# First layer's experts through routed slots, and the causal mask of its maxima as matmuls

### Which function is being tuned?

```python
# layer 0, attention: 16 heads, causal softmax
scores = jnp.einsum('bhtd,bhsd->bhts', q3, k3) * scale + q_on_dir[..., :, None] * k_on_dir[..., None, :]
scores = jnp.where(causal, scores, -jnp.inf)
attn = jax.nn.softmax(scores, axis=-1)
# layer 0, experts: B*S = 4096 tokens, D = 256, E = 4, H = 512
g = jax.nn.softmax(jnp.einsum('bsd,ed->bse', h_norm, router_w), axis=-1)
top2_w, top2_idx = jax.lax.top_k(g, 2)
top2_w = top2_w / (jnp.sum(top2_w, axis=-1, keepdims=True) + EPS_GATE)
hid = jax.nn.relu(layer_norm(jnp.einsum('bsd,edh->bseh', h, w1), ln_g, ln_b))
expert_out = jnp.einsum('bseh,ehd->bsed', hid, w2)
top2_out = jnp.take_along_axis(expert_out, idx, axis=-2)
out = layer_norm(jnp.sum(top2_out * top2_w[..., None], axis=-2), on_g, on_b)
```

### What does the change do?

Tokens are sorted by expert into slots of 128 rows: `S0` = 2 x 32 + 4 - 1 = 67 slots, each of one expert, written by indirect DMA into a zeroed scratch tensor. Each slot is loaded, transposed and taken through the expert, whose weights (w1, w2, norms) are loaded per slot at an index read from a register; the outputs are stored, and when all are there each tile gathers its two rows per token and mixes them. In layer 0 the mask of the maxima is added in PSUM by a matmul of the identity with a mask. SyncE's steps become a lane of the planner; the planner's `delay` is replaced by these lanes. The expert weights are no longer loaded in prep0, which now stores xn in rows in place of its transpose, fills the slots with zeros and turns the norms' gains. The diff is cut to its core.

```diff
+        self.S0 = 2 * self.TILES + self.E0 - 1
...
+            sp.wait_ge(zero_set, 1)
+            fill_slots(sp, d["xs0"], keep["zeros"], filled)
...
-                sp.wait_ge(xnT_ready, GT * it + GT)
+                sp.wait_ge(xn_ready, GT * it + GT)
                 apart(sp, tick)
-                sp.dma_start(d["xnT0"].rearrange("k p t -> p k t")[:, :, bass.ds(it * TOK, TOK)],
-                             xnT[:].rearrange("p k t j -> p k (t j)")).then_inc(rows_stored, 16)
+                sp.dma_start(d["xn0"].rearrange("(n p) c -> p n c", p=P)[:, bass.ds(it * GT, GT), :], xn[:])\
+                    .then_inc(xn_stored, 16)
...
+            sp.wait_ge(filled, 16 * FILLS)
+            sp.wait_ge(keep["w_in0"], 16 * (2 * S.E0 + 2))
+            for e in range(S.E0):
+                sp.dma_start(d["lnT"][e], keep["ln"][:, e].rearrange("p n k -> p (n k)")).then_inc(ln_turned, 16)
+            sp.wait_ge(ln_turned, 16 * S.E0)
+            sp.wait_ge(rows_stored, 1 + 16 * S.G)
+            sp.wait_ge(xn_stored, 1 + 16 * S.G)
...
+                dve.wait_ge(xn_stored, 1 + 16 * it)
...
+        c.link(nc.vector.tensor_scalar(pick[:], big[1][:], 1.5, None, ALU.is_lt))
...
+def fill_slots(sp, slots, zeros, filled):
+
+    rows = slots.rearrange("(n p) c -> p n c", p=P)
+    count = rows.shape[1]
+    for n in range(FILLS):
+        part = slice(count * n // FILLS, count * (n + 1) // FILLS)
+        sp.dma_start(rows[:, part, :], zeros[:].unsqueeze(1).broadcast_to([P, part.stop - part.start, zeros.shape[1]]))\
+            .then_inc(filled, 16)
...
+MASK_ON_PE = {0: True, 1: False}
+LATEST = {0: 0.86, 1: 1.0}
+ROWS_RING = 4
+SLOT_RING = 4
+WEIGHT_RING = 3
...
+                        put("pe", "peaks", ("peaks", (u, g, t, j, c, k)), w / 2400 + 0.06 * (masked and c == g), after, ("peaks", k))
+                        put("dve", "peak", ("peak", (u, g, t, j, c, k)), w / 960 + 0.155 + 0.17 * (not masked and c == g), [("peaks", k)], ("peak", k))
...
+def route_lanes(S, put, slots):
+    done = lambda name, n: [(name, n)] if n >= 0 else []
+    put("pe", "route", ("route", ()), 0.7, [], ("counted",))
+    put("dve", "route", ("route", ()), 9.0, [("counted",)], ("routed",))
+    for n in range(S.TILES):
+        put("sp", "row", ("row", (n,)), 0.6, done("scattered", n - ROWS_RING), ("row", n), lands=2.5)
+        put("pool", "scatter", ("scatter", (n,)), 2.6, [("routed",), ("row", n)], ("scattered", n), lands=2.5)
+    for n in range(slots):
+        put("sp", "fetch", ("fetch", (n,)), 3.0, [("routed",)] + done("out", n - WEIGHT_RING), ("fetch", n), lands=5.0)
+        put("sp", "slot", ("slot", (n,)), 0.6, [("scattered", S.TILES - 1)] + done("turn_x", n - SLOT_RING), ("slot", n), lands=2.5)
...
+def combine_lanes0(S, put):
+    done = lambda name, n: [(name, n)] if n >= 0 else []
+    for t in range(S.TILES):
+        put("pool", "gather", ("gather", (t,)), 2.6, [("slot stored", S.S0 - 1)] + done("mixed", t - 2), ("gathered", t), lands=2.5)
+        put("dve", "mix", ("mix", (t,)), 0.9, [("gathered", t)] + done("normed", t - GT), ("mixed", t))
+        put("dve", "out_stats", ("out_stats", (t,)), 0.85, [("mixed", t)] + done("normed", t - 1), ("varied", t))
+        put("pool", "out_rstd", ("out_rstd", (t,)), 0.6, [("varied", t)], ("out_rstd", t))
+        put("dve", "out_norm", ("out_norm", (t,)), 0.41, [("out_rstd", t)] + done("stored_ff", t - 1), ("normed", t))
+        put("pool", "gain", ("gain", (t,)), 1.5, [("normed", t)], ("gained", t))
+        put("sp", "store_ff", ("store_ff", (t,)), 0.5, [("gained", t)], ("stored_ff", t), lands=2.0)
...
+                limit = min(share(name) for name in ("scores", "peaks") if share(name) < 0.9999 or name == "scores")
+                limit = AHEAD + limit / LATEST[self.layer]
...
-    w1, w2, ln, ong, w_in = (keep[name] for name in ("w1", "w2", "ln", "ong", "w_in0"))
-    for e in range(w1.shape[2]):
-        sp.dma_start(w1[:, :, e, :], a["L0_ffn_w1"][e].rearrange("(k p) f -> p k f", p=P)).then_inc(w_in, 16)
-        sp.dma_start(w2[:, e], a["L0_ffn_w2"][e].rearrange("(k p) c -> p k c", p=P)).then_inc(w_in, 16)
+    ln, ong, w_in = (keep[name] for name in ("ln", "ong", "w_in0"))
...
+    def count(self, nc, pe, bank, counted):
+
+        N = self.S.TILES * self.E
+        pick = self.pick[:].rearrange("p n e -> p (n e)")
+        pe.wait_ge(self.tables, 4)
+        nc.tensor.matmul(bank[:, 0:N], self.tri[:], pick, start=True, stop=True)
+        nc.tensor.matmul(bank[:, N:2 * N], self.ones[:], pick, start=True, stop=True).then_inc(counted, 1)
...
+    def place(self, nc, dve, c, bank, routed):
+
+        NT, E, N = self.S.TILES, self.E, self.S.TILES * self.E
+        flat = lambda t: t[:].rearrange("p n e -> p (n e)")
+        own, total = bank[:, 0:N], bank[:, N:2 * N]
+        dve.wait_ge(self.tables, 4)
+        c.step(nc.vector.tensor_copy(self.tile[:], self.number[:]))
+        c.link(nc.vector.tensor_copy(flat(self.sums[0]), total))
...
+        last.then_inc(routed, 1)
...
+            w1 = [sb(f"w1_{n}", [P, KC, S.F0]) for n in range(WEIGHT_RING)]
+            w2 = [sb(f"w2_{n}", [P, PARTS, C]) for n in range(WEIGHT_RING)]
+            ln = [sb(f"ln_{n}", [P, 2, PARTS]) for n in range(WEIGHT_RING)]
+            route = Route(S, pool, S.E0, S.S0, keep["gate0"], keep["pick0"])
+            slot_x = [sb(f"slot_x{n}", [P, C]) for n in range(SLOT_RING)]
+            slot_y = [sb(f"slot_y{n}", [P, C]) for n in range(2)]
+            row_x = [sb(f"row_x{n}", [P, C]) for n in range(ROWS_RING)]
+            pair_y = [sb(f"pair_y{n}", [P, 2, C]) for n in range(2)]
...
+                elif kind == "row":
+                    n, = args
+                    ring = n % ROWS_RING
+                    if n >= ROWS_RING:
+                        sp.wait_ge(scattered[ring], 32 * (n // ROWS_RING))
                         apart(sp, tick)
-                        load_rows(u + 1, g)
-                elif kind == "out_norm":
-                    t, = args
-                    sp.wait_ge(fo_done, t + 1)
+                    sp.dma_start(row_x[ring][:], d["xn0"][n * P:(n + 1) * P, :]).then_inc(row_in[ring], 16)
+                elif kind == "fetch":
+                    n, = args
+                    ring = n % WEIGHT_RING
+                    if n == 0:
+                        sp.wait_ge(routed, 1)
+                    else:
+                        apart(sp, tick)
+                    if n >= WEIGHT_RING:
+                        wait_full(sp, ("slot taken", n - WEIGHT_RING))
+                        apart(sp, tick)
+                    e = sp.value_load(route.expert[0:1, n:n + 1], min_val=0, max_val=S.E0 - 1)
+                    sp.dma_start(w1[ring][:], a["L0_ffn_w1"][bass.ds(e, 1)].rearrange("o (k p) f -> p (o k) f", p=P))\
+                        .then_inc(weights_in[ring], 16)
+                    sp.dma_start(w2[ring][:], a["L0_ffn_w2"][bass.ds(e, 1)].rearrange("o (k p) c -> p (o k) c", p=P))\
+                        .then_inc(weights_in[ring], 16)
+                    sp.dma_start(ln[ring][:].rearrange("p n k -> p (n k)"), d["lnT"][bass.ds(e, 1)].rearrange("o p n -> p (o n)"))\
+                        .then_inc(weights_in[ring], 16)
+                elif kind == "slot":
+                    n, = args
+                    ring = n % SLOT_RING
+                    if n == 0:
+                        for r in range(ROWS_RING):
+                            sp.wait_ge(scattered[r], 32 * (S.TILES // ROWS_RING))
+                            apart(sp, tick)
+                    if n >= SLOT_RING:
+                        wait_full(sp, ("x taken", n - SLOT_RING))
+                        apart(sp, tick)
+                    sp.dma_start(slot_x[ring][:], d["xs0"][n * P:(n + 1) * P, :]).then_inc(slot_in[ring], 16)
...
+                    sp.dma_start(d["ys0"][n * P:(n + 1) * P, :], slot_y[n % 2][:]).then_inc(slot_stored[n % 2], 16)
...
+                elif kind == "scatter":
+                    n, = args
+                    ring = n % ROWS_RING
+                    pool_e.wait_ge(routed, 1)
+                    pool_e.wait_ge(row_in[ring], 16 * (n // ROWS_RING + 1))
+                    for j in range(2):
+                        at = bass.IndirectOffsetOnAxis(ap=route.slot[:, n, j:j + 1], axis=0)
+                        nc.gpsimd.indirect_dma_start(d["xs0"], at, row_x[ring][:], None).then_inc(scattered[ring], 16)
+                elif kind == "gather":
+                    t, = args
+                    if t == 0:
+                        for par in range(2):
+                            pool_e.wait_ge(slot_stored[par], 16 * ((S.S0 + 1 - par) // 2))
+                    if t >= 2:
+                        pool_e.wait_ge(mixed, t - 1)
+                    for j in range(2):
+                        at = bass.IndirectOffsetOnAxis(ap=route.slot[:, t, j:j + 1], axis=0)
```

(97 more changed lines are left out.)

235 lines of the change are left out of this document (150 added, 85 removed).

### What does the profiler show before the change?

One profiled execution on the slowest core, in us unless ns is written; L12 is line 12 of the kernel. 1 busy time (PEld: TensorE's weight loads), 2 busy tenths in 40 slices (PEclk: granted clock), 3 DMA queues, 4 the chain that ended last, 5 costly groups with the idle time before them and its releaser, 6 DMA issues. The chain is left out here.

```text
span 3248.7 us, 50191 instructions
## 1 busy us (share of the span) xinstructions
PE 2943.9 (91%) x17405; PEld 1507.9 (46%) x17652; DVE 2534.4 (78%) x6214; ACT 1620.0 (50%) x3428; POOL 498.9 (15%) x714
## 2 busy tenths in 40 slices
PE   5578999999999999999683899999999999999799
PEld 3333454454444454444352344444444444444388
DVE  6879888787978796863387888788878887878366
ACT  2332666565566565667332245555555555555411
POOL 3310111111111111111212000000000000000154
PEclk8787999999999999999897999999999999999999
DMA  6540010101010101000586504040404040400164
GB/s 231 191 127 9 10 43 9 44 9 45 9 43 11 43 11 41 8 7 8 186 278 162 69 2 57 9 62 4 62 4 64 13 54 15 51 9 6 46 195 140
DMA packets 255682, 193.89 MB, mean 60 GB/s; under 512 B 131025, under 2 KB 229362, under 8 KB 254418
## 3 DMA queue, kind: packets, MB, share of 16 engines
q1 hardware_dynamic: 254562, 188.81, 24.1%
q0 software_dynamic: 880, 1.98, 0.2%
HBM read 111.04 MB, written 79.69 MB: 59 GB/s over the span
## 5 line engine op out<-in xcount | busy, mean ns | idle before, releaser
L996 ACT ACTIVATE layer_probs<-layer_score 128x512 f32<-128x512 f32 (+3 forms) x2560 | 1263.5, 534 | 1112.0 <-PE layer_score L1170 874.6
L1036 DVE TENSOR_REDUCE layer_peaks<-layer_max 128x1 f32<-128x512 f32 x1536 | 976.7, 682 | 80.2 <-PE layer_max L1202 45.4
L1202 PE MATMUL layer_max<-layer_KZ,layer_QT 128*128 128x512 bf16 (+3 forms) x2417 | 771.3, 353 | 118.9 <-DMA layer_KZ<-kp 48.0
L1170 PE MATMUL layer_score<-layer_QT,layer_KZ 128*128 128x512 bf16 (+3 forms) x2456 | 761.4, 348 | 41.1 <-ACT layer_probs L996 23.0
L1039 DVE CUSTOM_DVE_ANT_0 layer_max<-layer_max,layer_reach 128x128 f32<-128x128 f32 (+3 forms) x1024 | 482.8, 511 | 100.1 <-PE layer_max L1202 93.7
L1183 PE MATMUL layer_sums<-layer_probs,layer_V 128*32 128x512 f32 (+3 forms) x5120 | 548.9, 536 | 2.2 <-POOL layer_probs L968 1.4
L1202 PEld LDWEIGHTS layer_max<-layer_KZ,layer_QT 128*128 128x128 bf16 x2560 | 236.1, 98 | 570.7 <-issue 203.7
L1170 PEld LDWEIGHTS layer_score<-layer_QT,layer_KZ 128*128 128x128 bf16 x2560 | 243.7, 98 | 404.2 <-ACT layer_probs L996 206.5
L968 POOL TENSOR_SCALAR_AFFINE_SELECT layer_probs<-layer_probs 128x512 f32<-128x512 f32 x256 | 163.1, 637 | 1566.8 <-ACT layer_probs L996 1566.6
L1253 PE MATMUL layer_work<-w,layer_hT 128*128 128x256 f32 x1024 | 300.7, 386 | 4.0 <-ACT layer_probs L996 0.9
L1234 PE MATMUL layer_work<-w,layer_XT 128*128 128x512 f32 x512 | 264.7, 601 | 2.5 <-DMA layer_XT<-xnT 2.3
(11 more groups left out here) (232 smaller groups left out, 2710.0 us busy)
## 6 DMA issues: line engine op xcount, KB each, us to landing
layer_QT<-qp SPq DMA_DIRECT2D x48, 256.0 KB, 13.9
layer_KZ<-kp SPq DMA_DIRECT2D x48, 256.0 KB, 15.4
va<-prep_va SPq DMA_DIRECT2D x8, 1024.0 KB, 3.9
layer_XT<-xnT SPq DMA_DIRECT2D x16, 512.0 KB, 4.3
layer_V<-va SPq DMA_DIRECT2D x8, 1024.0 KB, 8.7
y<-layer_y SPq DMA_DIRECT2D x64, 128.0 KB, 1.9
qp<-mid_part SPq DMA_DIRECT2D x8, 768.0 KB, 3.7
kp<-mid_part SPq DMA_DIRECT2D x8, 768.0 KB, 5.6
```

Of the source, the lines that this page charges most:

```text
L996: nc.scalar.activation(probs[:, m // 4 % QUADS, j, q0:TOK], score_b[m % SCORE_BANKS][:, q0:TOK], ACT.Exp)\
L1036: nc.vector.tensor_reduce(peaks[:, 4 * t + j, ch:ch + 1], max_b[k % MAX_BANKS][:], AX_X, ALU.max)\
L1170: nc.tensor.matmul(dst[:, q0:TOK], keys, queries, start=True, stop=True).then_inc(score_full, 1)
L1202: nc.tensor.matmul(dst[:, 0:w], queries, keys, start=True, stop=True).then_inc(peak_full, 1)
```

### How fast was the old version?

| | |
|---|---|
| median of 3 runs | 3258.0 us (3255.38 to 3259.32) |
| profiled execution: time, span | 3250.47 us, 3248.7 us |
| TensorE matmul busy | 2943.9 us, 91% |
| VectorE busy | 2534.4 us, 78% |
| ScalarE busy | 1620.0 us, 50% |
| GpSimd busy | 498.9 us, 15% |
| DMA, mean | 60 GB/s |
| granted TensorE clock, mean | 0.964 |

### What did the forecast say?

The prediction took TensorE to bound the first layer's stage (387.5 of 400 us busy). 170 us gained less 75 given back made 95 us, about 3160 us; it named 3155 us, between 3070 and 3240, faster by over 0.2% at 0.86.

### Did it help?

The kernel now needs 1.8% less time.

The changed kernel took 3196.97 us in the median of four runs (3192.89 to 3200.01), against 3256.69 us before: a ratio of 0.9817, 95% interval 0.98 to 0.9834. It is about 60 us faster. The profiled execution took 3200.01 us, its span is 3198.2 us.

A forecast was written before the change was run, and what follows sets the result against it.

The forecast's parts named there:

- main mechanism: First layer's stage: TensorE is the limit, and evaluating 67 slots instead of 128 tile-expert pairs takes net 170 us off the path.
- first stage: Stage before the first layer, DMA at 0.63: gains 8.8 MB of zeros, loses 4 MB of weights, 10 us longer.
- 67 slots with their transposes in place of 128 evaluations: First layer's stage, TensorE: 61/128 of 480 us goes, minus 230; 134 token transposes add some 20 us.
- the mask of the maxima as matmuls: First layer's stage: TensorE gains 512 small mask products, estimated at 0.08 us each or 40 us.
- start of the stage, until tokens are scattered: First layer's stage: attention runs alone for an estimated 120 us, VectorE nearly as loaded as TensorE; 20 us lost.
- gather and mix at the end: First layer's stage: 32 steps of perhaps 5 us after all slots are stored, attention filling TensorE partly; 45 us lost.
- VectorE's relief: First layer's maxima: masked maximum falls from 712 + 141 ns to plain 682 ns, some 60 us, beside the path.
- Sum: 170 - 75 = 95 us: Whole kernel: 170 us net off TensorE's path, less 20, 45 and 10 us given back; hence about 3160 us.
- The way to the other side: 128 indirect GpSimd transfers take 4 us or more each; scattering over 250 us, tail likewise; about 3290 us; slower 0.11.

### Why was the prediction right, and by how much it missed?

The kernel became 60 us faster. The prediction's sum had 95 us, and the time that it named, 3155 us, lies 103 us under the 3258.0 of the kernel before. The direction and the main mechanism were right. The sum was too good by 35 to 45 us, because the second layer, which it left out, got slower, and because the ends of the first layer's stage and the first stage cost more than it gave them. Term by term, in us, with the measured side from the profiled executions (TensorE's busy and idle time inside the first layer's stage, stage lengths elsewhere; the last stage changed by 0.5):

| term | forecast | measured |
|---|---|---|
| 67 slots with their transposes in place of 128 evaluations | -210 | -196 |
| the mask of the maxima as matmuls | +40 | +30 |
| start of the stage, until tokens are scattered | +20 | +13 |
| gather and mix at the end | +45 | +65 |
| first stage | +10 | +18 |
| the stage mid between the layers | none | +3 |
| second layer | none | +16 |
| sum | -95 | -51 |

**Main cause of the measured outcome.** The first layer's stage is bound by TensorE, and the change evaluates 67 slots where there were 128 evaluations. With this alone, the mask left on VectorE, the kernel took 3157.4 us, 94 us less than before: TensorE's busy time in that stage fell from 1322 to 1134 us. Twenty slots added to the changed kernel cost 72 us and left TensorE's idle time as it was, so one slot costs 3.5 to 3.8 us. The prediction had 230 us less for the evaluations and 20 more for the transposes of the slots. The 196 us are the 188 of busy time and 8 us of idle time less in the middle of the stage (records that the trace before lacks shift between the two and don't change their sum); from the cost of a slot one estimates 186 to 205. Moving the mask gave a third of the 94 us back.

**The mask as matmuls.** The prediction charged TensorE 40 us for it, 0.08 us a product, and called VectorE's relief, some 60 us, beside the path. A product took 0.05 to 0.06 us of TensorE, 30 us in all. Yet with the mask put back on VectorE the changed kernel was 33 us faster by the ratios, and in the profiled executions TensorE idled 16 us less as well, 11 of them in the tail, where the table counts them. So the term was right in sign and near in size, the size in part by luck. VectorE's relief was 24 to 29 us of its busy time, as the two records of a masked maximum (712 and 141 ns) overlap, and it was not needed: with the mask put back VectorE was busy 79% of the stage. The charge held only beside the slots: in the kernel before, the same move alone gave 3252.1 against 3252.0 us. There the start of the stage gained, where VectorE had been busy 79 of 85 us. A term that is read from the kernel before can have another size once another part of the change has shifted what binds.

**Head and tail of the stage.** The term that was mis-sized most inside the stage is the tail: 45 us for the gather and mix at the end, measured 65. TensorE idles 31 us beside the mixes, where the last 115 us of attention before the change had 9, and 57.6 us between attention's end and the next stage, where there were 15. Letting the experts end at 80% of attention in place of 86% took 29 us off, so that most of the tail was a matter of order and not of work. The head was nearer: 20 us for the time until all tokens are scattered, and TensorE idled 32 us in the first 109 of the stage where it had idled 19 in the first 127; 18.8 of it is one wait for a GpSimd step queued behind scatters.

**The first stage.** The term that made the first stage "10 us longer" for its bytes was mis-sized: it grew by 17.7. The prediction weighed bytes; what counted was the order on one queue. SyncE issued the zeros for 22 us and further loads behind them, so that the first store of the normalised rows left at 45.3 us, and VectorE waited 16.3 us for it. The stage grew by only 0.9 us when the same zeros were written in eight parts behind the stores.

**The second layer.** The step that failed outright is the sum's silence on it: "Sum: 170 - 75 = 95 us" counts two stages. The change rewrites the planner that both layers share, and the second layer, whose work is the same, took 16 us longer. With its old order put back alone it took 1366.7 us against 1380.4 (1364.3 before). This could be read from the diff: the planner's assumed time of a masked maximum and its load delays changed for both layers. Which of them costs the time was not tried.

**The way to the other side** did not come. It was that the indirect transfers take GpSimd 4 us or more each, and the kernel 3290 us. The scatters of the changed kernel (duration ns min/median/max, then first and last start us):

```profile
L1185 POOL DMA_INDIRECT xs<-layer_row_x,layer_slot_of x64: 959/963/1112, 219.3 to 305.2; - x64
```

One occupied GpSimd for 0.96 us, and one started every 1.27 us in the median. The last landed near 308 us, 117 us after the stage began, where the prediction had estimated 120.

### What carries over to other kernels?

Price an added step in the kernel as it will be after the whole change, not before it: the same 512 mask products cost nothing in one kernel and a third of the gain in the other. Price it by what the next instruction's start shows, as records that overlap count too much. When a diff touches a shared planner or a shared queue, compare the stages whose work didn't change as well; the stage lengths of two traces, side by side, show such a loss at once where a whole time hides it. And a step that needs all of an earlier stage (gather after the last slot) wants its start early enough that other work outlasts it.

### What did the runs show of the hardware?

Issuing a DMA held its engine for a long time when transfers were queued: a 128 KB load took SyncE 5.70 us to issue behind 8.8 MB of zeros, and 0.34 us without them.

Two of VectorE's operations on tiles in SBUF took 2.5 and 1.9 times as long beside GpSimd's products. Timeline of the changed kernel, first a mix with GpSimd waiting, then one beside its products:

```profile
1302.08 0.34 DVE L1337 TENSOR_SCALAR layer_acc<-layer_pair_y,layer_r_coef 128x256 f32<-128x256 f32 x1
1302.46 0.49 DVE L1338 SCALAR_TENSOR_TENSOR layer_acc<-layer_pair_y,layer_r_coef,layer_acc 128x256 f32<-128x256 f32 x1
...
1450.33 0.72 POOL L1203 TENSOR_TENSOR layer_fo<-layer_fo,ong 128x256 f32<-128x256 f32 x1 [0.53 <-DVE layer_fo L1352]
1450.36 0.85 DVE L1337 TENSOR_SCALAR layer_acc<-layer_pair_y,layer_r_coef 128x256 f32<-128x256 f32 x1
1451.13 0.72 POOL L1205 TENSOR_TENSOR layer_fo<-layer_fo,ong 128x256 f32<-128x256 f32 x1
1451.24 0.90 DVE L1338 SCALAR_TENSOR_TENSOR layer_acc<-layer_pair_y,layer_r_coef,layer_acc 128x256 f32<-128x256 f32 x1
```

Over all 32 tiles the first took 337 ns at the least and 846 in the median, the second 484 and 900. The few that met none of GpSimd's 128x256 products and no select took 337 to 489 and 484 to 488 ns, also where GpSimd was issuing an indirect DMA; those that ran beside one product for 0.6 us or more took 766 to 1227 and 893 to 910 ns. No run was made to isolate it. (The Trainium skill, "GPSIMD Engine Reference", section "8. Key points", says that GpSimd shares its SBUF interfaces with VectorE and that they contend when VectorE has two SBUF inputs or a two-port mode. The second operation has two tiles in SBUF as inputs and fits that; whether the first ran in such a mode no run shows.)
